# Other slots for the first context, its turns and the next input's passes in the second layer's schedule

## The chip, the cores and the metric

One core of one Trainium2 chip runs the whole program. The metric is the device time of the program in microseconds; lower is better. The core has a matmul engine (TensorE, PE in the profile), VectorE (DVE), ScalarE (ACT), GpSimd (POOL) and SyncE (SP, which here only issues DMAs). Each engine takes its own instructions in order and waits on semaphores that the others raise. PSUM is the memory that matmuls write, SBUF the one that all engines share.

## The reference, cut to what matters

Two layers of an audio tower on x of shape (32, 750, 192). The first layer (token attention with dilation, a gated linear attention, a mixture of experts) leaves h of shape (32, 384, 192). The change is in the second layer, 12 heads of 16 with one quantisation scale for the whole tensor, and an FFN 192 -> 768 -> 192:

```python
def _L1_attn_ref(x, Wq, bq, Wk, bk, Wv, bv, Wo, bo):
    xq = fake_quant_sym8(x)
    Q = (xq @ Wq + bq).reshape(B, N, H, D).transpose(0, 2, 1, 3)
    ...
    logits = jnp.einsum('bhnd,bhmd->bhnm', Q, K)
    attn = integer_approx_softmax(logits)
    ctx = jnp.einsum('bhnm,bhmd->bhnd', attn, V)
    ctx = ctx.transpose(0, 2, 1, 3).reshape(B, N, H * D)
    return ctx @ Wo + bo
def _L1_ffn_ref(x, in_weight, in_bias, out_weight):
    ...
    h = jax.nn.gelu(jnp.einsum('td,hd->th', xt, in_weight) + in_bias, approximate=False)
    out = jnp.einsum('th,ho->to', h, out_weight)
...
h = h + _L1_attn_ref(_layernorm(h, axis=-1), L1_attn_Wq, L1_attn_bq, L1_attn_Wk, L1_attn_bk, L1_attn_Wv, L1_attn_bv, L1_attn_Wo, L1_attn_bo)
h = h + _L1_ffn_ref(_layernorm(h, axis=-1), L1_ffn_in_weight, L1_ffn_in_bias, L1_ffn_out_weight)
```

## The kernel before, in words

The first layer runs until about 1590 us of the span and is not touched. Everything below is the last block of the program, the second layer, which handles the 32 inputs one after the other as a software pipeline written out by hand.

**Work of one input b.** 384 rows are 3 tiles of 128; 12 heads times 3 tiles are 36 score tiles of 128 x 384. They are walked as s = 0..8 and k = 0..3, n = 4s + k. Per score tile there are two matmuls. `scores` (L1911) makes the plain scores, of which VectorE takes the negative row maxima (`maxima`, L2230). One input later `shifted_scores` (L1933) makes them again with the maximum subtracted through three extra rows, and ScalarE turns them into the integer-approximated weights (`weights`, L2122), in 12 buffers. `weigh_values` (L1947) multiplies the four weight tiles of a group s with the values; groups 0-2, 3-5 and 6-8 make contexts j = 0, 1, 2, in two PSUM tiles in turn (`CT`).

**Context.** VectorE transposes a context out of PSUM and takes the reciprocals of its sums (`context_inverse`, L2239 and L2241), multiplies (`context`, L2245), GpSimd splits it in two fp16 parts (`split_context`, L1824, L1826), VectorE turns it (`turn_context`, L2252, output tiles xsT_a, xsT_b, probT for j = 0, 1, 2). With all three turned, PE projects (`project_out`, L1956), VectorE adds the residual (`add_attention`, L2259) and takes the norm's statistics (`norm_statistics`, L2265, L2270), GpSimd the deviation, VectorE normalises (`normalise`, L2276), PE transposes (`norm_transposes`, L1963), ScalarE copies the high parts (`split_high`, L2127, L2129), VectorE subtracts for the low parts (`split_low`, L2282, L2284), PE runs the FFN (`ffn_in`, six pieces through the helper line L348; `ffn_out`, L1979), ScalarE the gelu (`gelu`, L2135), VectorE the last add (`add_ffn`, L2291, three pieces).

**Next inputs.** `quantise(b, 0..3)` on VectorE normalises, scales, clips and rounds an input: pass 0 is three instructions (L2202) of 128 x 192 from one SBUF tile to another, pass 1 is L2207, pass 2 L2210, pass 3 L2213 and L2214. Before pass 0 SyncE has loaded the input (`load_quant`) and GpSimd has copied its statistics (`statistics`, L1774). Queries and keys follow on PE (L1885 to L1887), ScalarE adds biases, GpSimd splits them in fp16 parts (`split`, L1787 a cast, L1789 a difference, three times an input), SyncE writes the parts to DRAM and reads them back as stacked operands. GpSimd also splits the row maxima (`maxima_parts`, L1798 to L1810).

**The step.** `step(b, ...)` stands in each engine's program: shifted scores of b, scores of b+1, queries and keys of b+2, quantising of b+3, attention's end and FFN-in of f = b-1, FFN-out of e = b-2. Each (s, k) issues one shifted and one plain score matmul; behind k = 1 and k = 3 stand the other pieces, in an order written by hand. The two score matmuls use different halves of PE's rows. `S` and `T` are two PSUM buffers each for plain and shifted scores, so a score matmul waits for the maximum (or the weights) of the one two before it; `Q` are two more for all other products. Both plain and shifted matmuls of two k's form a burst. `par_`, the parity of b, picks buffers.

**Order around the change**, step b, before:
- VectorE: s=0 k=3 third inverse of f; s=1 k=1 its context; s=1 k=3 `add_ffn(e, 0)`; s=2 k=1 third turn of f; s=2 k=3 and s=3 k=1 the attention adds and statistics; s=3 k=3 first inverse of b, `add_ffn(e, 1)`; s=4 k=1 first context, first `scale_values` (L2220); s=4 k=3 first turn, `normalise`, `add_ffn(e, 2)`, second `scale_values`; s=5 k=3 `split_low`, pass 0; s=6 k=1 pass 1; s=6 k=3 second inverse; s=7 k=1 second context; s=7 k=3 second turn, pass 2; s=8 k=1 pass 3. In each slot the maximum of that (s, k) comes first.
- PE: `weigh_values` of group s-1 behind k=1 of each s; s=1 k=3 the last of queries and keys, `ffn_out(e, 0)`; s=2 k=3 and s=3 k=1 `project_out`; s=4 `values` in two parts around `ffn_out(e, 2)`; s=5 k=1 `norm_transposes`, which waits for both `scale_values`; nothing behind s=5 k=3; s=6 to 8 the six `ffn_in`. `ffn_in(f, 0)` waits for the low split.

The lines of the code where each of these waits stands:

Of the kernel before, what the change touches and what calls it, by code (L numbers as in the profile page):

```python
# [110 lines left out]
def tower(nc, x, w_a, w_b, we_a, we_b, w_down_e, wq_a, wq_b, w_down0, w_out1, w_o, consts, params, out):  # L111
    B, S, _ = x.shape
# [15 lines left out]
    with ctx:  # L128
# [174 lines left out]
        first = sb("first", [P, NTAB])  # L303
# [1368 lines left out]
        with nc.Block() as block:  # L1672
# [97 lines left out]
            def _(pool):  # L1770
# [49 lines left out]
                def split_context(b, j):  # L1820
                    pool.wait_ge(cx_step.sem, cx_step.nth(b, 2 * j + 2))
                    c32 = ctt[:].rearrange("p (c i) -> p c i", i=2 * DH)[:, :, 0:DH]
                    stand(pool)
                    nc.gpsimd.tensor_copy(cx16[:, :, 0:DH], c32).then_inc(cx_split.sem, 1)  # L1824
                    pool.wait_ge(cx_split.sem, cx_split.nth(b, 2 * j + 1))
                    nc.gpsimd.tensor_tensor(cx16[:, :, DH:2 * DH], c32, cx16[:, :, 0:DH], ALU.subtract).then_inc(cx_split.sem, 1)  # L1826

                def step(b, attn, nxt, n2, n3, f):
                    if attn:
                        maxima_parts(b, 1)  # L1830
                    if f is not None:
                        add_bias(f)
                    if n2:
                        split(b + 2, 0)
                    if f is not None:
                        split_context(f, 2)
                    if n2:
                        for i in range(1, 3):
                            split(b + 2, i)
                    if f is not None:  # L1840
                        deviation(f)
                    if attn:
                        split_context(b, 0)
                    if n3:
                        statistics(b + 3)
                    if nxt:
                        maxima_parts(b + 1, 0)
                    if attn:
                        split_context(b, 1)

                nc.gpsimd.partition_all_reduce(allmax[:], absmax[:, 0:1], P, RMAX).then_inc(allmax_ready.sem, 1)
                statistics(0)
# [9 lines left out]
                for i in range(3):  # L1862
                    split(1, i)
                maxima_parts(0, 0)
                step(0, True, True, True, True, None)
                with pool.Fori(1, B - 3) as b:
                    step(b, True, True, True, True, b - 1)
                for b in range(B - 3, B + 1):
                    step(b, b < B, b + 1 < B, b + 2 < B, b + 3 < B, b - 1)

            @block.tensor
            def _(pe):
# [110 lines left out]
                def step(b, par_, first, attn, nxt, n2, f, e):  # L1983
                    q0, q1 = par_, 1 - par_

                    for s in range(NS):
                        for k in range(4):
# [3 lines left out]
                                scores(b + 1, 1 - par_, s, k)  # L1991
                            if k == 1 and s == 0 and f is not None:
                                weigh_values(f, 1 - par_, NS - 1, False)
                            if k == 1 and s > 0 and attn:
                                weigh_values(b, par_, s - 1, first)
                            if k == 1 and s == 0:
                                if e is not None:
# [196 lines left out]
            def _(dve):  # L2194
# [92 lines left out]
                def add_ffn(e, par_, t, q):  # L2287
                    dve.wait_ge(out_done.sem, out_done.nth(e, t + 1))
                    if t == 0:
                        dve.wait_ge(out_stored.sem, out_stored.before(e))  # L2290
                    nc.vector.tensor_tensor(ho[:, t, :], Q[q][:, 0:D], h4[par_][:, t, :], ALU.add).then_inc(ho_ready.sem, 1)  # L2291

                def step(b, par_, first, attn, nxt, n3, f, e):
                    q0, q1 = par_, 1 - par_
                    for s in range(NS):
                        for k in range(4):
                            if nxt:
                                maxima(b + 1, s, k)
                            if k == 3 and s == 0 and f is not None:
                                context_inverse(f, 1 - par_, 2, False)  # L2300
                            if k == 1 and s == 1 and f is not None:
                                context(f, 2, False)
                            if k == 3 and s == 1 and e is not None:
                                add_ffn(e, par_, 0, q0)
                            if k == 1 and s == 2 and f is not None:
                                turn_context(f, 2, False)
                            if k == 3 and s == 2 and f is not None:
                                add_attention(f, 1 - par_, 0, q0)
                            if k == 1 and s == 3 and f is not None:
                                add_attention(f, 1 - par_, 1, q1)  # L2310
                                norm_statistics(f, 1 - par_)
                            if k == 3 and s == 3:
                                if attn:
                                    context_inverse(b, par_, 0, first)
                                if e is not None:
                                    add_ffn(e, par_, 1, q0)
                            if k == 1 and s == 4:
                                if attn:
                                    context(b, 0, first)
                                if nxt:  # L2320
                                    scale_values(b + 1, 1 - par_, 0, q1)
                            if k == 3 and s == 4:
                                if attn:
                                    turn_context(b, 0, first)
                                if f is not None:
                                    normalise(f, 1 - par_)
                                if e is not None:
                                    add_ffn(e, par_, 2, q0)
                                if nxt:
                                    scale_values(b + 1, 1 - par_, 1, q1)  # L2330
                            if k == 3 and s == 5:
                                if f is not None:
                                    split_low(f, q0)
                                if n3:
                                    quantise(b + 3, 0)
                            if k == 1 and s == 6 and n3:
                                quantise(b + 3, 1)
                            if k == 3 and s == 6 and attn:
                                context_inverse(b, par_, 1, first)
                            if k == 1 and s == 7 and attn:  # L2340
                                context(b, 1, first)
                            if k == 3 and s == 7 and attn:
                                turn_context(b, 1, first)
                            if k == 3 and s == 7 and n3:
                                quantise(b + 3, 2)
                            if k == 1 and s == 8 and n3:
                                quantise(b + 3, 3)

                fill(dve, 32)
                dve.wait_ge(allmax_ready.sem, allmax_ready.nth(0))  # L2350
# [122 lines left out]
```

## Time and profile before

| | us |
|---|---|
| median of 3 runs | 2820.2 (2818.34 to 2820.68) |
| the profiled execution | 2818.38 |
| its span | 2816.6 |
| PE busy | 2417.3 (86%) |
| VectorE busy | 1995.3 (71%) |
| ScalarE busy | 1378.2 (49%) |
| GpSimd busy | 1374.3 (49%) |

Times in the profile are microseconds from the start of the span, durations of one instruction are ns where the view says so. The profiled execution's own time is its span and 1.8 us around it. A matmul's record contains the time in which its columns run through the array, so records of successive matmuls overlap; where PE stands is read from the starts. A line "x3" is a merged run of instructions. A bracket at the end of a row is the engine's idle time before it and who ended it. Names of tiles are those of the storage: xn is also the quantised input, h_even the loaded one, qd a context, cx its fp16 parts, ho the output, ffx the FFN's input.

### The profile page before, as it was taken

How to read it: one execution, taken by the hardware profiler on the slowest of the kernel's cores; microseconds unless marked ns; L12 is line 12 of the kernel's file. 1: busy time of each engine (PE TensorE's matmuls, PEld its weight loads, DVE VectorE, ACT ScalarE, POOL GpSimd, SP SyncE). 2: the span in 40 equal slices, each digit the busy share in tenths (PEclk: the TensorE clock that was granted, in tenths of full speed). 3: DMA queues.
4: the chain of work that ended last, by engine and by line, in shares of the span. 5: the costliest groups of instructions: out<-in, count | busy, mean ns of one | idle time of the engine just before them, and what ended most of it. 6: DMA issues, size and time to landing. Idle time of an engine off the chain costs nothing. (4 is left out here: it accounts for less than half of the span.)

```text
span 2816.6 us, 61887 instructions
## 1 busy us (share of the span) xinstructions
PE 2417.3 (86%) x16840; PEld 1548.0 (55%) x16841; DVE 1995.3 (71%) x5613; ACT 1378.2 (49%) x2800; POOL 1374.3 (49%) x2193
## 2 busy tenths in 40 slices
PE   4699999999999967999900179999999999999998
PEld 3578887878888745777600024444444444444444
DVE  4678888888888732333358478888888888888883
ACT  2333333333433312444323147676666667676664
POOL 1466767777676744666657423333333333333321
PEclk9899999999999988999955579999999999999999
DMA  4354343443334324555468222222222222222210
GB/s 141 96 135 105 96 102 103 100 105 101 105 96 102 92 72 128 136 129 137 120 213 279 90 74 75 76 76 74 73 76 76 74 77 73 77 77 77 76 50 18
DMA packets 389597, 280.49 MB, mean 100 GB/s; under 512 B 205248, under 2 KB 350688, under 8 KB 389408
## 3 DMA queue, kind: packets, MB, share of 16 engines
q1 hardware_dynamic: 363424, 238.63, 32.0%
q0 software_dynamic: 26112, 41.13, 4.5%
q8 instruction: 28, 0.46, 0.1%
q14 instruction: 33, 0.27, 0.0%
HBM read 105.46 MB, written 133.27 MB: 85 GB/s over the span
## 5 line engine op out<-in xcount | busy, mean ns | idle before, releaser
L2122 ACT ACTIVATE big<-ps,cst 128x384 int32<-128x384 f32 x1152 | 602.6, 577 | 220.5 <-PE ps L1933 218.1
L2230 DVE TENSOR_REDUCE negmax<-ps 128x1 f32<-128x384 f32 x1152 | 580.7, 545 | 139.8 <-PE ps L1911 135.4
L348 PE MATMUL ps<-ffx,wa_hi 128*128 128x384 f16 x1152 | 379.1, 330 | 7.5 <-DVE h L1165 5.2
L1947 PE MATMUL ps<-big 128*32 128x384 f32 x2304 | 246.8, 500 | 0.5 <-ACT big L2122 0.4
L938 ACT ACTIVATE silu<-ps 128x384 f32<-128x384 f32 x192 | 94.1, 490 | 264.1 <-PE ps L348 263.8
L810 PE MATMUL ps<-wdown,gu 128*128 128x192 f32 x1152 | 203.7, 328 | 1.8 <-DVE pos_odd L1136 1.1
L1454 DVE TENSOR_TENSOR gu<-ps,stacks 128x512 f32<-128x512 f32 x56 | 58.8, 1049 | 198.7 <-PE ps L1331 198.7
L348 PEld LDWEIGHTS ps<-ffx,wa_hi 128*128 128x128 f16 x1152 | 112.7, 98 | 147.6 <-issue 82.5
L810 PEld LDWEIGHTS ps<-wdown,gu 128*128 128x128 f32 x1152 | 189.8, 191 | 2.4 <-issue 1.2
L348 PE MATMUL ps<-ffx,wb_hi 128*128 128x384 f16 x576 | 188.8, 328 | 0.0
L348 PE MATMUL ps<-ffx,wb_lo 128*128 128x384 f16 x576 | 188.8, 328 | 0.0
L348 PE MATMUL ps<-ffx,wa_lo 128*128 128x384 f16 x576 | 188.8, 328 | 0.0
L1911 PE MATMUL ps<-stacks 48*128 48x384 f16 x576 | 166.6, 343 | 20.7 <-DMA stacks<-parts_scratch 13.3
L1933 PE MATMUL ps<-stacks 64*128 64x384 f16 x576 | 159.3, 331 | 16.8 <-ACT big L2122 11.6
L1798 POOL TENSOR_SCALAR nmf<-negmax 128x24 f32<-128x24 f32 x64 | 17.0, 266 | 320.2 <-DVE negmax L2230 320.2
L1877 PE MATMUL ps<-id,qnat 128*128 128x128 f16 x192 | 17.2, 229 | 181.4 <-DVE qnat L2214 180.8
L1933 PE MATMUL ps<-gu 64*128 64x384 f16 x576 | 157.4, 331 | 14.0 <-ACT big L2122 13.3
L1911 PE MATMUL ps<-gu 48*128 48x384 f16 x576 | 160.5, 332 | 0.3 <-DVE negmax L2230 0.2
L1343 PE MATMUL ps<-wdown_e,gu 128*128 x896 | 156.4, 328 | 2.4 <-issue 2.4
L1343 PEld LDWEIGHTS ps<-wdown_e,gu 128*128 128x128 f32 x896 | 150.2, 192 | 10.6 <-issue 2.7
L1310 POOL DMA_INDIRECT routed_y_scratch<-hid,owner_even x112 | 108.1, 965 | 63.3 <-issue 27.5
L1824 POOL CAST cx<-qd 128x192 f16<-128x192 f32 x96 | 32.9, 343 | 216.3 <-DVE qd L2245 216.3
(356 smaller groups left out, 6277.2 us busy)
## 6 DMA issues: line engine op xcount, KB each, us to landing
big<-routed_y_scratch SPq DMA_DIRECT2D x32, 576.0 KB, 5.0
h_scratch<-h SPq DMA_DIRECT2D x48, 288.0 KB, 4.7
x16a_scratch<-xh SPq DMA_DIRECT2D x32, 288.0 KB, 2.3
h2r<-h_scratch SPq DMA_DIRECT2D x32, 288.0 KB, 4.8
base_scratch<-h SPq DMA_DIRECT2D x32, 288.0 KB
big<-base_scratch SPq DMA_DIRECT2D x32, 288.0 KB, 3.0
h_even<-h_scratch SPq DMA_DIRECT2D x32, 288.0 KB, 2.7
parts_scratch<-decay SPq DMA_DIRECT2D x96, 96.0 KB, 1.8
```

The costliest lines, as they stand in the source:

```text
L348: last = nc.tensor.matmul(out_, w, a, start=i == 0, stop=i == len(terms) - 1)
L810: last = nc.tensor.matmul(D3[:, t, 0:D], gu[:, j, cols(t)], wdown0[:, j, :], start=j == 0, stop=j == HS0 - 1)
L938: nc.scalar.activation(silu[:, i % 2, :], G[i % 2][:, 0:N], ACT.Silu).then_inc(silu_ready.sem, 1)
L1310: nc.gpsimd.indirect_dma_start(yt_dram[:, :], to, y_tile[p][:, c, :], None).then_inc(y_sent[p].sem, 16)
L1343: last = nc.tensor.matmul(Y4[:, t, 0:D], h_tile[p][j][:, cols(t)], wdown_e[:, bass.ds(e + j, 1), :], start=j == 0, stop=j == 1)
L1454: nc.vector.tensor_tensor(fourth(h_tile[p][0]), by_token(UT[p]), by_token(s_tile[p][0]), ALU.mult).then_inc(hid1_ready.sem, 1)
L1824: nc.gpsimd.tensor_copy(cx16[:, :, 0:DH], c32).then_inc(cx_split.sem, 1)
L1911: nc.tensor.matmul(S[n % 2], st_[r, h // 2, cols(s % NT)], st_[r, NG + h // 2, :], start=True, stop=True).then_inc(s_psum.sem, 1)
L1933: nc.tensor.matmul(T[n % 2], st_[r, NG + h // 2, cols(s % NT)], st_[r, h // 2, :], start=True, stop=True).then_inc(sT_psum.sem, 1)
L1947: last = nc.tensor.matmul(ct[k * 32:k * 32 + 32], v1[par_][m][:, at:at + 2 * DH], pT[(4 * s + k) % 12].bitcast(F32), start=m == 0, stop=m ...
L2122: nc.scalar.activation(pT[n % 12], T[n % 2], ACT.Relu, scale=LOG2E * BITS, bias=cst[:, K_QSC:K_QSC + 1]).then_inc(p_ready.sem, 1)
L2230: nc.vector.tensor_reduce(negmax[:, s % NT, h % 2, h // 2:h // 2 + 1], S[n % 2], AX.X, ALU.max, negate=True).then_inc(max_ready.sem, 1)
```

## The change

Four moves, and nothing is computed differently. On VectorE the first inverse goes from s=3 k=3 to s=5 k=1, the first context from s=4 k=1 to s=6 k=1, the first turn from s=4 k=3 to s=6 k=3; the second inverse from s=6 k=3 to s=7 k=1, the second context from s=7 k=1 to s=7 k=3, the second turn from s=7 k=3 to s=8 k=3. The next input's passes go to the list `QUANT`: pass 0 from s=5 k=3 to s=1 k=3 (last in the slot, behind `add_ffn(e, 0)`), pass 1 stays at s=6 k=1, pass 2 from s=7 k=3 to s=7 k=1, pass 3 stays at s=8 k=1. On PE the fifth group's products (`weigh_values` of s-1 = 4) go from behind k=1 of s=5 to behind k=3. On GpSimd the first `split_context` of b goes behind the maxima parts of b+1, and `statistics` is last in the step and one input further ahead (b+4), with one more before the loop.

```diff
--- before.py
+++ after.py
@@ -1825,7 +1825,7 @@
                     pool.wait_ge(cx_split.sem, cx_split.nth(b, 2 * j + 1))
                     nc.gpsimd.tensor_tensor(cx16[:, :, DH:2 * DH], c32, cx16[:, :, 0:DH], ALU.subtract).then_inc(cx_split.sem, 1)
 
-                def step(b, attn, nxt, n2, n3, f):
+                def step(b, attn, nxt, n2, n4, f):
                     if attn:
                         maxima_parts(b, 1)
                     if f is not None:
@@ -1839,14 +1839,13 @@
                             split(b + 2, i)
                     if f is not None:
                         deviation(f)
-                    if attn:
-                        split_context(b, 0)
-                    if n3:
-                        statistics(b + 3)
                     if nxt:
                         maxima_parts(b + 1, 0)
                     if attn:
+                        split_context(b, 0)
                         split_context(b, 1)
+                    if n4:
+                        statistics(b + 4)
 
                 nc.gpsimd.partition_all_reduce(allmax[:], absmax[:, 0:1], P, RMAX).then_inc(allmax_ready.sem, 1)
                 statistics(0)
@@ -1862,11 +1861,12 @@
                 for i in range(3):
                     split(1, i)
                 maxima_parts(0, 0)
+                statistics(3)
                 step(0, True, True, True, True, None)
-                with pool.Fori(1, B - 3) as b:
+                with pool.Fori(1, B - 4) as b:
                     step(b, True, True, True, True, b - 1)
-                for b in range(B - 3, B + 1):
-                    step(b, b < B, b + 1 < B, b + 2 < B, b + 3 < B, b - 1)
+                for b in range(B - 4, B + 1):
+                    step(b, b < B, b + 1 < B, b + 2 < B, b + 4 < B, b - 1)
 
             @block.tensor
             def _(pe):
@@ -1991,7 +1991,7 @@
                                 scores(b + 1, 1 - par_, s, k)
                             if k == 1 and s == 0 and f is not None:
                                 weigh_values(f, 1 - par_, NS - 1, False)
-                            if k == 1 and s > 0 and attn:
+                            if s > 0 and k == (3 if s == 5 else 1) and attn:
                                 weigh_values(b, par_, s - 1, first)
                             if k == 1 and s == 0:
                                 if e is not None:
@@ -2290,6 +2290,8 @@
                         dve.wait_ge(out_stored.sem, out_stored.before(e))
                     nc.vector.tensor_tensor(ho[:, t, :], Q[q][:, 0:D], h4[par_][:, t, :], ALU.add).then_inc(ho_ready.sem, 1)
 
+                QUANT = [(1, 3), (6, 1), (7, 1), (8, 1)]
+
                 def step(b, par_, first, attn, nxt, n3, f, e):
                     q0, q1 = par_, 1 - par_
                     for s in range(NS):
@@ -2309,42 +2311,33 @@
                             if k == 1 and s == 3 and f is not None:
                                 add_attention(f, 1 - par_, 1, q1)
                                 norm_statistics(f, 1 - par_)
-                            if k == 3 and s == 3:
-                                if attn:
-                                    context_inverse(b, par_, 0, first)
-                                if e is not None:
-                                    add_ffn(e, par_, 1, q0)
-                            if k == 1 and s == 4:
-                                if attn:
-                                    context(b, 0, first)
-                                if nxt:
-                                    scale_values(b + 1, 1 - par_, 0, q1)
+                            if k == 3 and s == 3 and e is not None:
+                                add_ffn(e, par_, 1, q0)
+                            if k == 1 and s == 4 and nxt:
+                                scale_values(b + 1, 1 - par_, 0, q1)
                             if k == 3 and s == 4:
-                                if attn:
-                                    turn_context(b, 0, first)
                                 if f is not None:
                                     normalise(f, 1 - par_)
                                 if e is not None:
                                     add_ffn(e, par_, 2, q0)
                                 if nxt:
                                     scale_values(b + 1, 1 - par_, 1, q1)
-                            if k == 3 and s == 5:
-                                if f is not None:
-                                    split_low(f, q0)
-                                if n3:
-                                    quantise(b + 3, 0)
-                            if k == 1 and s == 6 and n3:
-                                quantise(b + 3, 1)
+                            if k == 1 and s == 5 and attn:
+                                context_inverse(b, par_, 0, first)
+                            if k == 3 and s == 5 and f is not None:
+                                split_low(f, q0)
+                            if k == 1 and s == 6 and attn:
+                                context(b, 0, first)
                             if k == 3 and s == 6 and attn:
+                                turn_context(b, 0, first)
+                            if k == 1 and s == 7 and attn:
                                 context_inverse(b, par_, 1, first)
-                            if k == 1 and s == 7 and attn:
+                            if k == 3 and s == 7 and attn:
                                 context(b, 1, first)
-                            if k == 3 and s == 7 and attn:
+                            if k == 3 and s == 8 and attn:
                                 turn_context(b, 1, first)
-                            if k == 3 and s == 7 and n3:
-                                quantise(b + 3, 2)
-                            if k == 1 and s == 8 and n3:
-                                quantise(b + 3, 3)
+                            if n3 and (s, k) in QUANT:
+                                quantise(b + 3, QUANT.index((s, k)))
 
                 fill(dve, 32)
                 dve.wait_ge(allmax_ready.sem, allmax_ready.nth(0))
```

## Rows read from the trace of the kernel before

**Rows 1.** Windows view: stretch, busy us of PE, PEld, DVE, ACT, POOL; clock; DMA
```profile
1700.00:2700.00 1000.00, 962.92 (x7333) 472.49 (x7333) 832.09 (x2050) 703.09 (x1394) 326.44 (x750) 1.00 0.28 75
```

**Rows 2.** PE's line of the output projection, what it waited for: us, times
```profile
  DVE probT L2252: 7.8, 30
```

**Rows 3.** Timeline of VectorE, step 13, around s=1, k=3: start, us, line, idle before
```profile
2117.84 0.36 DVE L2291 TENSOR_TENSOR ho<-ps,xs 128x192 f32<-128x192 f32 x1 [1.66 <-PE ps L1979]
2118.14 1.02 DVE L2230 TENSOR_REDUCE negmax<-ps 128x1 f32<-128x384 f32 x2
```

**Rows 4.** Timeline of PE, step 13, first matmul of the output projection
```profile
2119.70 0.26 PE L1956 MATMUL ps<-xh_even,xsT_a 128*128 128x192 f16 x1
```

**Rows 5.** Timeline of VectorE, step 13, s=3 to s=6
```profile
2125.28 0.57 DVE L2239 STREAM_TRANSPOSE qd<-ps 128x384 f32<-128x384 f32 x1
...
2126.03 0.29 DVE L2291 TENSOR_TENSOR ho<-ps,xs 128x192 f32<-128x192 f32 x1
...
2129.02 0.57 DVE L2252 STREAM_TRANSPOSE xsT_a<-cx 128x384 f16<-128x384 f16 x1
...
2133.34 0.55 DVE L2282 TENSOR_TENSOR ffx<-ps,ffx 128x384 f16<-128x384 f32 x1
...
2134.50 0.96 DVE L2202 TENSOR_SCALAR xn<-h_even,mvq,rstdq 128x192 f32<-128x192 f32 x3
2135.38 1.01 DVE L2230 TENSOR_REDUCE negmax<-ps 128x1 f32<-128x384 f32 x2
```

**Rows 6.** Timeline of PE, step 13, s=4 to s=6
```profile
2127.07 0.33 PE L1933 MATMUL ps<-gu 64*128 64x384 f16 x1
...
2127.58 1.24 PE L1979 MATMUL ps<-wout,hid 128*128 128x192 f32 x6
...
2129.97 0.33 PE L1933 MATMUL ps<-gu 64*128 64x384 f16 x1
...
2130.41 0.85 PE L1947 MATMUL ps<-big 128*32 128x384 f32 x8
2131.19 0.55 PE L1963 MATMUL ps<-cst,xn 128*128 128x128 f32 x3
...
2131.99 0.33 PE L1933 MATMUL ps<-gu 64*128 64x384 f16 x1
...
2133.24 0.32 PE L1933 MATMUL ps<-gu 64*128 64x384 f16 x1 [0.74 <-ACT big L2122]
...
2135.66 0.33 PE L1933 MATMUL ps<-gu 64*128 64x384 f16 x1
...
2136.71 0.34 PE L348 MATMUL ps<-ffx,wa_hi 128*128 128x384 f16 x1
```

**Rows 7.** Timeline of ScalarE, step 13, the first split
```profile
2131.77 0.49 ACT L2127 ACTIVATE ffx<-ps 128x384 f16<-128x384 f32 x1 [0.30 <-PE ps L1963]
```

**Rows 8.** Timelines of GpSimd (steps 13, 14) and VectorE (step 14)
```profile
2118.16 0.92 POOL L1789 TENSOR_TENSOR forget<-qk,forget 128x384 f16<-128x384 f32 x1
...
2134.37 0.24 POOL L1804 TENSOR_TENSOR nmr<-nmf,nm_a 128x24 f32<-128x24 f32 x1
...
2154.06 0.92 POOL L1789 TENSOR_TENSOR forget<-qk,forget 128x384 f16<-128x384 f32 x1
...
2154.16 1.01 DVE L2230 TENSOR_REDUCE negmax<-ps 128x1 f32<-128x384 f32 x2
```

**Rows 9.** Timelines of VectorE and GpSimd where the last stage begins
```profile
1574.57 10.38 DVE L2202 TENSOR_SCALAR xn<-h_even,mvq,rstdq 128x192 f32<-128x192 f32 x3
...
1581.98 2.28 POOL L1857 MEMSET big<- 128x384 f32 x6
```

**Rows 10.** Timelines of GpSimd and VectorE in step 31
```profile
2755.77 1.41 POOL L1780 TENSOR_TENSOR h<-h,par 128x576 f32<-128x576 f32 x1
...
2756.41 0.98 DVE L2245 TENSOR_TENSOR qd<-qd,sinv 128x192 f32<-128x192 f32 x1
```

**Rows 11.** VectorE's line of that product: ns min/median/max
```profile
L2245 DVE TENSOR_TENSOR qd<-qd,sinv x96: 344/348/985, 1663.8 to 2787.4; 128x192 f32<-128x192 f32 x96
```

## The prediction

> **What bounds the kernel now.** I read the page first: the change touches only the last stage, from about 1640 us on, so the rest of the span is fixed. The windows view shows TensorE (PE) busy 963 of 1000 us there, VectorE 832, ScalarE 703 [rows 1]. No engine is at its limit everywhere. Each step does 36 pairs of score matmuls, two pairs at a time ("a burst"), and behind each burst one piece of other work. Scores for the next input go through two PSUM buffers that VectorE empties with a maximum, shifted scores through two that ScalarE empties, and PE takes its queue in order. So a step lasts as long as PE's queue plus the places where PE waits, and I walk the queue place by place. I took step 13; the same row of step 14 comes 36.02 us later (2154.16 against 2118.14) [rows 3, 8]. A burst that waits for nothing takes 0.44 us (2129.97 to 2130.41), the products of a group 0.78 (2130.41 to 2131.19) [rows 6]. Places that matter:
> (a) s=2, k=3: PE waits for the third context's turn: in 30 steps of 32 what ended last before the output projection was VectorE's turn [rows 2]. It stands behind two maxima that start at 2118.14, and the projection starts at 2119.70 [rows 3, 4], 1.56 later: 0.94 for the maxima, 0.57 for the turn (as at 2129.02 [rows 5]) and 0.05 to PE. VectorE is the limit here.
> (b) s=5, k=3: nothing stands behind this burst. It starts at 2131.99, the next at 2133.24 [rows 6]: 1.25 us, 0.81 more than a free one. The wait is for ScalarE, 0.74 us by the row; its two splits, begun at 2131.77 [rows 7], stand ahead of the weights.
> (c) s=6, k=3: 2135.66 to 2136.71, 1.05 us, 0.61 too many [rows 6]. VectorE is late: its low split starts at 2133.34, the next input's first pass at 2134.50, and only at 2135.38 the maxima [rows 5].
>
> **The change, part by part.** Times without a group are worked out from these rows, with the same spacings.
> 1. First pass of the next input, from s=5 to s=1, k=3. It stands behind the add of the FFN piece in VectorE's queue. That add waits for PE until 2117.84, so the 1.7 us in which VectorE idles before it stay unused [rows 3], and the maxima of s=2, which started at 2118.14 [rows 3], come after three passes: 0.88 us (2134.50 to 2135.38 [rows 5]). Behind them wait the turn and, through it, the projection at (a); everything after starts 0.88 later. Price +0.88.
> 2. The first context's inverse leaves s=3: 0.75 (2125.28 to 2126.03). VectorE then no longer holds back the scores of s=4, k=3; that burst took 0.51 (2127.07 to 2127.58 [rows 6]) against 0.43 or 0.44 for a free one: gain 0.08.
> 3. The turn leaves s=4, k=3 (0.57 at 2129.02). The second scaling of values stood behind it and now hangs on PE alone; PE is 0.80 late, starts the matmuls for it at 2130.43, and I estimate its start at 2130.92, its end at 2131.33.
> 4. The fifth group's products leave the burst of s=5, k=1. The norm transposes, at 2131.19 behind them [rows 6], now wait for that scaling: 2131.38, only 0.19 late instead of 0.80. But ScalarE's weights of s=5 were moved by 0.80 too; its split starts at 2132.19 against 2131.77 [rows 7], 0.42 late. The products (0.78) fill the hole at (b) and cost nothing: cover is ScalarE's split and first weights, and without it they would cost 0.78. After (b) PE is 0.42 late: gain 0.38.
> 5. The inverse, 0.75, now comes at s=5 ahead of the maxima of k=2, so the low split starts at 2133.86 and ends about 2134.99. Its reader on PE comes at 2135.16: 0.1 us of room. The first pass is gone, the maxima of s=6 start at 2135.02 instead of 2135.38, the hole (c) closes although PE comes in 0.42 late: PE leaves it 0.20 early. Gain 0.62.
> 6. Context, second pass, turns and the second context at s=6 to s=8: VectorE comes out of s=6 0.36 earlier than before and waits for PE's FFN pieces from there on; that wait covers pieces of at most 0.75, and without it each costs its length. GpSimd's splits of the contexts, moved behind the maxima parts, end near 2137.4, the turn reads them at 2137.6. SyncE's load for the fourth input ahead is issued where it was, 10 us before its new use; GpSimd's statistics wait for the third pass at s=7 and stand last. I take nothing for all of these.
> Sum without what follows: +0.88 - 0.08 - 0.38 - 0.62 = -0.20 a step.
> 7. What the first pass meets on GpSimd. At s=1, k=3 GpSimd runs the last difference of the next input's split: 2118.16, 0.92 us; in step 14 it starts at 2154.06, before VectorE's maxima at 2154.16, in step 13 after them by 0.02 [rows 8]. The trace shows both engines in each other's way. The very first three such passes took 10.38 us instead of 0.96, from 1574.57 to 1584.95, as GpSimd's memsets ran to 1584.26 [rows 5, 9]: in effect they began when the memsets ended. A VectorE product from SBUF with a median of 0.348 once took 0.98 when a GpSimd add of 1.41 us had begun at 2755.77 [rows 10, 11]: it got through 0.14 before the add's recorded end. So in steps like 14 the passes start near 2154.84 instead of 2154.16: +0.68. In steps like 13 pass one goes first; if GpSimd gets in before pass two, the rest waits until 2119.12 and the maxima start at about 2119.7 instead of 2119.02: +0.70. If VectorE keeps its turn through all three passes, nothing. Bounds per step: 0 to +0.70. I take +0.70 in both kinds, because a 0.92 us operation is nearest to rows 10, and a pass is only a third of the wait; but the upper end is less sure than 1 to 6.
> At the old place GpSimd's small operations lay beside the passes (0.24 us from 2134.37 [rows 8]) and three passes still took 0.96 [rows 5]. The Trainium skill's page "SBUF — State Buffer", section "Who interferes with whom", says that a VectorE operation in a two-port mode and a GpSimd operation exclude each other for the whole instruction, the later one blocking fully. Read to the letter with the recorded spans, it would have made those passes at the old place longer by what was left of 0.24 us, which the trace does not show; by it the new place costs one whole difference in steps like 14 and, since it names the instruction as the unit, also in steps like 13.
> Total per step -0.20 + 0.70 = +0.50. It applies where there is a first pass and an FFN add: steps 2 to 28, 27 of them: +13.5. Steps 29 to 31 have no first pass, keep gain 4 and lose about 0.46 each: -1.4. Steps 0 and 1 have no such add: nothing. Sum +12.
>
> **Time.** The profiled execution took 2818.4 us, its span 2816.6; the median is 2820.2, 1.8 above it. 2818.4 + 12 = 2830.4, on the median's scale 2832.
>
> **Rivals.** *GpSimd does not matter* (the passes at the new place take 0.96 as at the old one [rows 5]): 27 x -0.20 - 1.4 = -6.8, 2813. This is the faster case. Its mechanism is the hole at s=5, k=3 filled and VectorE relieved at s=6; it decides when the collision costs under about 0.2 a step. For it: small operations cost nothing. Against it: 10.38 and 0.98 us. *Collision in every second step* (VectorE keeps its turn when first): 27 x -0.20 + 13 x 0.70 - 1.4 = +2.3, 2822.5, no change. For it: the 0.02 us by which VectorE leads in step 13, and memsets issued back to back that never let VectorE in. *Low split as new wait*: the 0.1 us of room at point 5 is used up, and the hole at (c) reopens by up to the 0.75 of the inverse: up to 27 x 0.3 = +8 on either case.
>
> **How the numbers follow.** What can be told from no change is about 0.2%, 5.6 us: faster is under 2814.6, slower over 2825.8. Forecast (both kinds of steps) 0.45, with the low split's extra on top 0.07: slower. Every second step 0.24, no change, a part of it over the line with the low split. GpSimd doesn't matter 0.20, of which a quarter ends within 0.2%; the rest, 0.04, spreads. Faster 0.20, same 0.28, slower 0.52. The range takes in the three main cases with their errors of about 0.1 us a step: 2812 to 2837; the likeliest case alone is 2828 to 2837.
>
> **What would show it.** In the changed profile: the group of first passes (L2202 before, three of them 0.96 us) with single ones stretched to near 1 us; the wait for the turn at the projection larger by 0.9 (rival) or 1.6 (forecast) us in step 13's place; the 0.74 us wait before s=6 gone from PE; the maxima at s=6 within 0.4 us of their scores. Passes at 0.96 for three refute point 7. If the projection is not later by at least 0.8 us, point 1 is wrong.

## The result and the profile after

The changed kernel takes 2834.65 us (median of 5 runs, 2831.58 to 2837.19), the kernel before beside it 2820.68 (5 runs, 2818.34 to 2822.02): 14.0 us more, ratio 1.0051 with a 95% interval of 1.0036 to 1.0066. That is slower, as forecast (2832).

The step has become longer. The first rows are PE's first transposes (L1877, of the quantised input) in steps 2, 13 and 28 of the kernel before, the second fence shows the same of the changed one:

```profile
1714.53 0.51 PE L1877 MATMUL ps<-id,qnat 128*128 128x128 f16 x6
...
2110.68 0.51 PE L1877 MATMUL ps<-id,qnat 128*128 128x128 f16 x6
...
2650.53 0.51 PE L1877 MATMUL ps<-id,qnat 128*128 128x128 f16 x6
```

```profile
1723.40 0.51 PE L1877 MATMUL ps<-id,qnat 128*128 128x128 f16 x6
...
2124.05 0.51 PE L1877 MATMUL ps<-id,qnat 128*128 128x128 f16 x6
...
2670.22 0.51 PE L1877 MATMUL ps<-id,qnat 128*128 128x128 f16 x6
```

26 steps take 936.00 us before and 946.82 after: 36.00 and 36.42 us a step, +0.42 where +0.50 was forecast.

Step 13 on VectorE after (step 14's passes at the end), then on GpSimd in both steps:

```profile
2131.21 0.36 DVE L2291 TENSOR_TENSOR ho<-ps,xs 128x192 f32<-128x192 f32 x1 [1.66 <-PE ps L1979]
2131.49 1.67 DVE L2202 TENSOR_SCALAR xn<-h_even,mvq,rstdq 128x192 f32<-128x192 f32 x3
2133.07 1.01 DVE L2230 TENSOR_REDUCE negmax<-ps 128x1 f32<-128x384 f32 x2
2134.01 0.56 DVE L2252 STREAM_TRANSPOSE probT<-cx 128x384 f16<-128x384 f16 x1
...
2146.20 0.57 DVE L2239 STREAM_TRANSPOSE qd<-ps 128x384 f32<-128x384 f32 x1
...
2148.43 0.55 DVE L2284 TENSOR_TENSOR ffx<-ps,ffx 64x384 f16<-64x384 f32 x1
2149.01 1.02 DVE L2230 TENSOR_REDUCE negmax<-ps 128x1 f32<-128x384 f32 x2
...
2167.99 1.51 DVE L2202 TENSOR_SCALAR xn<-h_even,mvq,rstdq 128x192 f32<-128x192 f32 x3
```

```profile
2131.55 0.92 POOL L1789 TENSOR_TENSOR forget<-qk,forget 128x384 f16<-128x384 f32 x1
...
2167.89 0.92 POOL L1789 TENSOR_TENSOR forget<-qk,forget 128x384 f16<-128x384 f32 x1
```

The idle time before the FFN add is unchanged (1.66, [rows 3]); the passes stand behind it. They take 1.67 and 1.51 us instead of 0.96 [rows 5]. By the starts on record VectorE is first in step 13 (2131.49, GpSimd's difference 2131.55) and the difference in step 14 (2167.89 before 2167.99). Both kinds are stretched, and in both it is the first of the three instructions alone that is; the timeline of a window that holds only its first moment gives it by itself (the two behind it take 0.37 us each as ever):

```profile
2131.49 1.09 DVE L2202 TENSOR_SCALAR xn<-h_even,mvq,rstdq 128x192 f32<-128x192 f32 x1
...
2167.99 0.93 DVE L2202 TENSOR_SCALAR xn<-h_even,mvq,rstdq 128x192 f32<-128x192 f32 x1
```

The maxima of s=2 follow at 2133.07.

PE in step 13 after, from the projection to the second FFN piece:

```profile
2133.68 0.33 PE L1911 MATMUL ps<-stacks 48*128 48x384 f16 x1 [0.88 <-DVE negmax L2230]
...
2134.62 0.26 PE L1956 MATMUL ps<-xh_even,xsT_a 128*128 128x192 f16 x1 [0.15 <-DVE probT L2252]
...
2145.49 0.54 PE L1963 MATMUL ps<-cst,xn 128*128 128x128 f32 x3 [0.17 <-DVE big L2220]
...
2146.29 0.33 PE L1933 MATMUL ps<-gu 64*128 64x384 f16 x1
...
2146.72 0.85 PE L1947 MATMUL ps<-big 128*32 128x384 f32 x8
2147.67 0.32 PE L1933 MATMUL ps<-gu 64*128 64x384 f16 x1
...
2150.09 0.33 PE L1933 MATMUL ps<-gu 64*128 64x384 f16 x1
...
2150.53 0.34 PE L348 MATMUL ps<-ffx,wa_hi 128*128 128x384 f16 x1
```

The bracket at 2133.68 is new: a score matmul waits 0.88 us for the maxima. The hole before s=6 is filled by the products (2146.72), and no wait for ScalarE stands at 2147.67, where the same matmul of the kernel before had 0.74 [rows 6]. The burst of s=6, k=3 takes 0.44 us (2150.09 to 2150.53) where it took 1.05. Over the whole stage, PE's waits in the changed kernel and then in the kernel before (us in total, times, longest):

```profile
PE ps L1911 <- DVE negmax L2230: 28.5, 41, 1.0
...
PE ps L1933 <- ACT big L2122: 3.2, 8, 0.6
```

```profile
PE ps L1933 <- ACT big L2122: 24.8, 38, 0.9
...
PE ps L1911 <- DVE negmax L2230: 2.9, 7, 1.0
```

So the wait of the shifted scores for ScalarE went from 24.8 to 3.2 us, and that of the plain scores for the maxima grew from 2.9 to 28.5. VectorE's busy time rose from 1995.3 to 2027.0 us although its instructions are the same: the time for which it is held up stands in its records as work.

### The profile page after: what moved, and what is told of

The parts are those of the page before. It is cut to its first block and busy times, and to the rows that moved or that the text cites. A ratio compares the mean times of both kernels' runs of the same rounds, so it can differ in the third digit from the quotient of the medians.

```text
span 2835.4 us, 61859 instructions
## 1 busy us (share of the span) xinstructions
PE 2416.2 (85%) x16840; PEld 1547.8 (55%) x16841; DVE 2027.0 (71%) x5613; ACT 1376.7 (49%) x2800; POOL 1378.2 (49%) x2193
## 5 line engine op out<-in xcount | busy, mean ns | idle before, releaser
L1877 PE MATMUL ps<-id,qnat 128*128 128x128 f16 x192 | 17.2, 229 | 186.6 <-DVE qnat L2214 186.4
L1157 DVE TENSOR_TENSOR gu<-ps,silu 128x384 f32<-128x384 f32 x192 | 106.2, 553 | 41.9 <-ACT silu L938 26.4
```

The costliest lines, as they stand in the source:

```text
L1157: nc.vector.tensor_tensor(gu[:, i, :], U[i % 2][:, 0:N], silu[:, i % 2, :], ALU.mult).then_inc(hid_ready.sem, 1)
```

## The experiments

All differences below are to the kernel before, timed beside it on the same chip. The length of a step is worked out as above, from PE's first transposes of steps 2 and 28.

| kernel | us, median | before beside it | ratio (95%) | a step, us |
|---|---|---|---|---|
| pass ahead of the add | 2803.55 | 2826.22 | 0.9919 (0.9902 to 0.9935) | 35.13 |
| pass back at s=5 | 2816.39 | 2826.22 | 0.9964 (0.9952 to 0.9977) | 35.59 |
| pass alone | 2855.67 | 2826.22 | 1.0104 (1.0087 to 1.0120) | 37.02 |
| 191 columns | 2839.66 | 2826.22 | 1.0044 (1.0027 to 1.0061) | 36.48 |
| pass at s=2 | 2809.06 | 2823.62 | 0.9952 (0.9935 to 0.9969) | 35.40 |
| products back | 2850.94 | 2823.62 | 1.0104 (1.0087 to 1.0122) | 36.95 |
| products alone | 2821.33 | 2823.62 | 0.9995 (0.9985 to 1.0004) | 35.92 |
| GpSimd waits | 2818.03 | 2823.62 | 0.9980 (0.9970 to 0.9989) | 35.77 |
| ahead, and GpSimd waits | 2795.14 | 2824.79 | 0.9895 (0.9878 to 0.9911) | 34.93 |
| before, pass ahead | 2814.28 | 2824.79 | 0.9963 (0.9949 to 0.9977) | 35.62 |

**Pass ahead of the add.** Is it the pass's position behind a wait that costs?

```diff
+                            if k == 3 and s == 1 and n3:
+                                quantise(b + 3, 0)
                             if k == 3 and s == 1 and e is not None:
                                 add_ffn(e, par_, 0, q0)
...
-                            if n3 and (s, k) in QUANT:
+                            if n3 and (s, k) in QUANT[1:]:
```

> The changed kernel with one edit: the first pass of the next input still in the slot s=1, k=3 of VectorE, but ahead of the FFN add instead of behind it. Theory (the price is the pass standing behind a wait, in front of the maxima): the passes start about 1.7 us earlier, in VectorE's wait for PE. They meet a GpSimd cast and a difference there, so three of them may take 1.5 to 2.1 us instead of 0.96 and delay the add by 0 to 0.3 us. The projection then starts within 0.3 us of its old place after the quantised input's transposes (9.0 us, against 10.6 in the changed kernel), a step lasts 34.9 to 35.2 us instead of 36.4, and the time is 2792 to 2803 us. Rival (the context's later slots cost, not the pass): the projection moves up but the time stays above 2825 us, as VectorE is late at s=5 and s=6.

It takes 22.7 us less than the kernel before, 35.13 us a step. Step 13 on VectorE, then PE's projection:

```profile
2111.74 2.14 DVE L2202 TENSOR_SCALAR xn<-h_even,mvq,rstdq 128x192 f32<-128x192 f32 x3
2113.80 0.34 DVE L2291 TENSOR_TENSOR ho<-ps,xs 128x192 f32<-128x192 f32 x1
...
2106.31 0.51 PE L1877 MATMUL ps<-id,qnat 128*128 128x128 f16 x6
...
2115.61 0.26 PE L1956 MATMUL ps<-xh_even,xsT_a 128*128 128x192 f16 x1 [0.15 <-DVE probT L2252]
```

The passes are even longer here (2.14 us, as each of the three meets an operation of GpSimd's: a cast, a difference, a cast), but they lie in VectorE's wait and delay the add by about 0.3 us only; the projection starts 9.30 us after the step's transposes (2106.31), against 9.02 before and 10.57 in the changed kernel. The rival, that the context's later slots cost, falls: they are all still in this kernel.

**Pass back at s=5.** `QUANT = [(5, 3), (6, 1), (7, 1), (8, 1)]`, everything else as changed.

> The changed kernel with the first pass back at s=5, k=3, behind the low split; every other move stays. Theory: the projection starts at its old place, the 0.08 and the 0.38 to 0.46 us of points 2 and 4 are kept, but VectorE comes to the maxima of s=6 only 0.33 us earlier than in the kernel before, so the hole at s=6, k=3 stays open and a step gains 0.33 us: 2808 to 2812 us. Rival (the moves of the context cost something themselves): no faster than the kernel before, 2820 us or more.

9.8 us less than before, 35.59 us a step against an expected 35.67. The moves without the pass are a gain. The hole at s=6, k=3 is open, as expected; step 13, PE's first two FFN pieces:

```profile
2137.10 0.34 PE L348 MATMUL ps<-ffx,wa_hi 128*128 128x384 f16 x1
...
2139.14 0.34 PE L348 MATMUL ps<-ffx,wa_hi 128*128 128x384 f16 x1
```

2.04 us lie between them, where the kernel before has 1.97 and the changed kernel 1.35 (2149.18 to 2150.53).

**Pass alone.** The kernel before with pass 0 behind the add of s=1, k=3, nothing else on VectorE, PE or ScalarE moved.

```diff
                             if k == 3 and s == 1 and e is not None:
                                 add_ffn(e, par_, 0, q0)
+                            if k == 3 and s == 1 and n3:
+                                quantise(b + 3, 0)
...
-                                if n3:
-                                    quantise(b + 3, 0)
```

> The kernel before with the first pass alone moved to s=1, k=3 behind the FFN add (and GpSimd's statistics taken one input further ahead, as it needs). Theory: +0.88 and +0.63 to 0.70 before the projection, -0.61 because the hole at s=6, k=3 closes: +0.9 to +1.0 us a step and 1.9 us in step 1, 2846 to 2850 us, slower than the whole change. Rival (the pass's move is what gains at s=6 and the rest of the change is idle): 2835 us as the whole change.

29.5 us more, 15.5 more than the whole change costs. Two of its 26 steps are 1.6 us longer than their like, for another reason (last section), which is 3 us of it. The passes take 1.66 us in step 13, as in the changed kernel, and the projection starts 10.57 us after that step's transposes (those at 2126.70): the price is the pass's, and the rest of the change wins a part of it back.

**191 columns.** Does the stretching go when the passes can't take a faster mode?

```diff
-                            last = nc.vector.tensor_scalar(qx[:, t, :], h1[:, t, :], mvq[:, t, 0:1], rstdq[:, t:t + 1],
+                            last = nc.vector.tensor_scalar(qx[:, t, 0:D - 1], h1[:, t, 0:D - 1], mvq[:, t, 0:1], rstdq[:, t:t + 1],
```

> The changed kernel; each instruction of the first pass works on 191 of the 192 columns, so the last column of every tile isn't normalised anew. 
A miss. Steps 13 and 14 on VectorE:

```profile
2134.18 1.67 DVE L2202 TENSOR_SCALAR xn<-h_even,mvq,rstdq 128x191 f32<-128x191 f32 x3
...
2170.68 1.51 DVE L2202 TENSOR_SCALAR xn<-h_even,mvq,rstdq 128x191 f32<-128x191 f32 x3
```

The passes take 1.67 and 1.51 us, and the kernel is 13.4 us above the one before, as the whole change (its step is 36.48 instead of 36.42 us because one of the 26 is 1.6 us longer, see the last section). The expectation rested on an odd width taking the mode away, and nothing supports that. The Trainium skill's page "VectorE: DVE Perf Modes", section "What auto-detection actually checks", asks for a two-port mode that the outermost dimensions longer than one be both even, or equal for source and destination, and here both have 191, so by that page the mode stays; the trace, with no pass faster or slower than at 192, agrees. The run tells nothing against GpSimd as the cause, and whether the passes stand in such a mode no run here shows; a later run takes GpSimd's operation away.

**Pass at s=2.** `QUANT = [(2, 1), (6, 1), (7, 1), (8, 1)]`: behind the third turn, when GpSimd has ended.

> The changed kernel with the first pass at s=2, k=1, behind the third turn and ahead of the maxima of k=2. Theory: it stands neither before the turn nor beside a GpSimd operation (GpSimd ends its difference 0.5 us earlier), so three passes take 0.96 us and the projection starts at its old place, 9.0 us; the maxima of s=2, k=2 come 0.88 us late, which delays PE at s=3 by 0.4 to 0.5 us. With the gains of 1.08 us behind it a step takes 35.3 to 35.5 us: 16 to 22 us below the kernel before. Rival (any first pass ahead of s=3 costs its full 0.88 us): a step of 35.8 us, 6 us below the kernel before at most.

35.40 us a step, in the middle of what was expected; 14.6 us below the kernel before, 1.4 less than the 16 expected. Step 13:

```profile
2119.52 0.57 DVE L2252 STREAM_TRANSPOSE probT<-cx 128x384 f16<-128x384 f16 x1
2120.01 0.92 DVE L2202 TENSOR_SCALAR xn<-h_even,mvq,rstdq 128x192 f32<-128x192 f32 x3
...
2111.12 0.51 PE L1877 MATMUL ps<-id,qnat 128*128 128x128 f16 x6
...
2120.15 0.26 PE L1956 MATMUL ps<-xh_even,xsT_a 128*128 128x192 f16 x1
```

The passes take 0.92 us and the projection starts at 9.03. The same instructions, begun 8.89 instead of 7.44 us after the step's transposes, behind the turn and behind GpSimd's difference, turn a loss of 14 us into a gain of 14.6.

**Products back.** `if k == 1 and s > 0 and attn: weigh_values(b, par_, s - 1, first)` in the changed kernel.

> The changed kernel with the fifth group's products back behind k=1 of s=5. Theory: the norm transposes come 0.5 us later, ScalarE's split with them, and the hole after s=5, k=3 is there again with 0.4 us more on the step: 36.8 us, 25 to 29 us above the kernel before. Rival (VectorE's relief at s=6 makes all of the gain): same as the whole change, 14 us above the kernel before.

27.3 us more than before; most steps take 36.76 and 36.90 us, 0.41 above the changed kernel, and two take 1.6 us more. The move of the products is worth 0.41 us a step where it stands (0.38 forecast).

**Products alone** on the kernel before.

> The kernel before with the fifth group's products alone moved to behind k=3 of s=5. Theory: the transposes wait for the second scaling of values, which VectorE ends only 0.1 us earlier than they started, and VectorE is still late at s=6, k=2 and 3: 0 to 3 us below the kernel before, no change. Rival (the hole of 0.8 us is worth its length): 10 us or more below.

35.92 us a step, 2.3 us less, ratio 0.9995 with 1 inside its interval: no change that can be told. Alone, the hole's 0.81 us is worth 0.08: the products have left, but the transposes then wait for VectorE's scaling (0.68 us in step 13), and VectorE is still late at s=6.

**GpSimd waits.** The changed kernel; GpSimd starts the third part of its split only when VectorE's pass 0 is done.

```diff
                         for i in range(1, 3):
+                            if i == 2 and n3:
+                                pool.wait_ge(xq_ready.sem, xq_ready.nth(b + 3, 1))
                             split(b + 2, i)
```

> The changed kernel; GpSimd waits with the third part of its split of the next input until VectorE's first pass is done, so nothing of GpSimd's runs beside it. The run with 191 columns left the passes at 1.51 and 1.66 us, so an odd width does not part the two engines; this one takes GpSimd's operation away. Theory (what stretches the passes is GpSimd's 0.92 us difference): three passes take 0.96 us in both kinds of steps, a step 35.75 to 35.85 us, 1 to 6 us below the kernel before. Rival (the passes are slow at this place whatever GpSimd does): 1.5 us and more again, 13 us above the kernel before.

Step 13 on VectorE and GpSimd (VectorE's and PE's lines are two further down here, L2204 is the pass):

```profile
2117.78 0.95 DVE L2204 TENSOR_SCALAR xn<-h_even,mvq,rstdq 128x192 f32<-128x192 f32 x3
...
2119.00 0.50 POOL L1787 CAST forget<-qk 128x384 f16<-128x384 f32 x1 [1.69 <-DMA parts_scratch<-qk_min]
2119.58 0.91 POOL L1789 TENSOR_TENSOR forget<-qk,forget 128x384 f16<-128x384 f32 x1
```

The passes are back at 0.95 us, a step takes 35.77 us (35.75 to 35.85 expected), and the kernel is 5.6 us faster than the one before. Against the changed kernel that is 0.65 us a step: the collision was this large and GpSimd's operation its cause. GpSimd does its last difference about 1.8 us later in the step, and that costs nothing visible. The first pass still stands behind the wait here, with no collision: the projection starts 9.86 us after step 13's transposes, 0.84 later than before.

**Ahead, and GpSimd waits.** Both: pass 0 ahead of the add, GpSimd waiting with the second and third part.

> The changed kernel with the first pass ahead of the FFN add (as in the first experiment) and GpSimd waiting with the second and third part of its split until that pass is done. Theory: three passes back at 0.96 us, all inside VectorE's wait for PE, so the add starts as PE allows (7.2 us after the transposes, against 7.5 with the passes at 2.1 us) and the projection at 9.0 to 9.3: a step of 34.8 to 35.0 us, 28 to 34 us below the kernel before. What GpSimd loses, about 1 us, stays without effect, as it has nothing to do until the norm's deviation. Rival (GpSimd's delay reaches PE through the stored parts and the stacked operands): a step above 35.1 us, no better than the first experiment's 22 us.

Step 13 on VectorE, GpSimd and PE:

```profile
2111.72 0.95 DVE L2204 TENSOR_SCALAR xn<-h_even,mvq,rstdq 128x192 f32<-128x192 f32 x3
2113.46 0.36 DVE L2293 TENSOR_TENSOR ho<-ps,xs 128x192 f32<-128x192 f32 x1 [0.80 <-PE ps L1981]
...
2112.94 0.50 POOL L1787 CAST qk_min<-silu 128x384 f16<-128x384 f32 x1 [1.12 <-DMA parts_scratch<-decay]
...
2106.30 0.51 PE L1879 MATMUL ps<-id,qnat 128*128 128x128 f16 x6
...
2115.33 0.26 PE L1958 MATMUL ps<-xh_even,xsT_a 128*128 128x192 f16 x1
```

The passes (0.95 us) lie wholly in VectorE's wait, of which 0.80 us is left; the projection starts at 9.03, its place in the kernel before. 34.93 us a step, 29.7 us less than the kernel before, ratio 0.9895 (0.9878 to 0.9911). This version beats both kernels.

**Before, pass ahead.** The kernel before with pass 0 alone moved ahead of the add.

> The kernel before with only the first pass moved, to s=1, k=3 ahead of the FFN add. Theory: +0.2 to 0.3 us at the projection, -0.61 us because the hole at s=6, k=3 closes, and nothing else: a step of 35.6 to 35.7 us, 8 to 12 us below the kernel before. The other moves of the change are then worth 0.5 us a step on top (the first experiment's 35.13). Rival (without the moved context and products PE gains nothing at s=6, as the hole only moves to the next burst): 0 to 3 us below.

35.62 us a step, 10.5 us less. Against the first experiment (35.13) the other moves of the change are worth 0.49 us a step.

## Why the prediction was right

The prices and the gains are there where they were forecast; the way in which the collision strikes in every second step was not as described, and a part of the agreement of the totals is luck. By its steps, in step 13, with starts counted from the step's first transposes (2110.68 before, 2124.05 after):

| | before | after | difference | forecast |
|---|---|---|---|---|
| projection | 9.02 | 10.57 | +1.55 | +0.88 + 0.70 = +1.58 |
| norm transposes | 20.51 | 21.44 | +0.93 | +0.19 + 0.70 = +0.89 |
| first burst of s=6 | 22.56 | 23.62 | +1.06 | +0.42 + 0.70 = +1.12 |
| second FFN piece | 26.03 | 26.48 | +0.45 | -0.20 + 0.70 = +0.50 |

- Point 1 (the pass behind a wait, +0.88): shown by the pair that differs in it with no collision in either, "GpSimd waits" and "ahead, and GpSimd waits": 35.77 - 34.93 = 0.84. They also differ in which part of the split GpSimd holds back, which had no effect to be seen.
- Points 2 to 5 (gains of 1.08): 36.00 - 34.93 = 1.07 in "ahead, and GpSimd waits", which has them with neither price. The parts aren't independent: the products alone gave 0.08, in the changed kernel 0.41; the hole at s=6, k=3 closes as soon as pass 0 leaves s=5 (0.38 a step with the pass alone moved ahead, net of about 0.3 for its delayed add) and is open with the pass back.
- Point 5's rival, the low split as a new wait, stayed away: the split's second part ends at 2148.98 (2149.01 is the start of what stands behind it), the FFN piece starts at 2149.18, after the products, without a bracket. The room was there, 0.2 rather than 0.1 us.
- Point 6 (nothing for the rest) is not tested part by part; the sums close without it.
- Point 7 (the collision, 0 to +0.70, taken as +0.70 in both kinds): 0.71 in steps like 13 and 0.55 in steps like 14, from the passes' rows; 0.65 a step from the pair "changed, GpSimd waits". The rival "every second step" falls: in steps like 13 VectorE's record begins 0.06 us before GpSimd's, and it is held up all the same. But the mechanism given for these steps was wrong. It let pass one go through and held up pass two; the trace shows pass one itself at 1.09 us and the other two at 0.37. That this too comes to about 0.70 is luck in the account of it, for either way the hold ends with GpSimd's difference. In steps like 14 the price was 0.68 by rows 10 and is 0.55, since the held pass ends 0.12 us after GpSimd's record and not 0.24 as worked out from that product.
- The sum over steps: 26 x 0.42 = 10.8 us from step 2 to 28. Steps 0 and 1, costed at nothing, were mis-sized: from the transposes of step 1 to those of step 2 it takes 36.13 instead of 34.27 us. There is no FFN add in step 1, but the passes stand before the turn just the same, beside more of GpSimd's work (2.11 us for three, at 1693.54). How much of the 1.86 us is theirs stays open: with the pass back at s=5 this step takes 36.37 us, with the pass alone 34.91, and TensorE's mean granted clock in it is 0.93 before, 0.90 after, 0.85 and 0.92 in these two. From the transposes of step 28 to the end it takes 0.9 us less, against 1.4 forecast.
- The stage as a whole grew by 11.8 us in the profiled execution, against 12 forecast. That this is so close is luck in part: the 27 steps gave about 2 us less than their 13.5, and step 1 the 1.86 that the forecast put at nothing. The span grew by 18.8, since the first layer, whose code is the same, ended 7 us later: the first transposes start at 1587.0 before and at 1594.1 after. Among the profiled executions of the experiments that start lies between 1587.5 and 1594.5, whatever the kernel. Medians of 5 runs differ by 14.0 (by the interval 10 to 19), so how much of the 2 us between 11.8 and 14.0 is the change's is open.
- The chance of a faster kernel, 0.20, is slightly more than its parts give: 0.15 from "GpSimd doesn't matter" and at most the 0.04 that spreads.

## What to carry to other kernels

In an engine's queue an operation that nobody waits for goes ahead of an instruction that waits, not behind it: 0.96 us of work behind a wait of 1.66 us cost 0.84 us a step, ahead of it almost nothing. Before a VectorE pass between SBUF tiles is moved, look at what GpSimd does at the new place, and read the price from any stretched row of the trace. A hole on PE is worth what its latest feeder allows: the same product move gave 0.08 us in one schedule and 0.41 in the other.

## What the runs showed of the hardware that was not expected

**A held instruction ends 0.11 to 0.12 us after GpSimd's record, and turns are taken per instruction.** Counted record by record from 1640 us on, 300 instructions of pass 0 in eight of these kernels take more than 0.42 us instead of 0.37, and every one of them ends 0.11 to 0.12 us after the record of a GpSimd cast or difference of 128 x 384: in step 13 of the changed kernel the instruction at 2132.58, the difference at 2132.46. The same 0.11 stands behind the memsets of [rows 9], where the first instruction alone takes 9.80 us and VectorE isn't let in between eight memsets. It also fits the old place, where small operations cost nothing: GpSimd's 0.24 us from 2134.37 [rows 8] end 0.27 us before the first instruction's own end at 2134.88, so nothing is left to wait for.

That a VectorE run of three instructions, once first, keeps GpSimd out was a rival of the prediction. It does not. With the pass at s=2, the second of three is held in step 1, VectorE's row above GpSimd's:

```profile
1694.29 1.07 DVE L2202 TENSOR_SCALAR xn<-h_even,mvq,rstdq 128x192 f32<-128x192 f32 x1
...
1694.33 0.91 POOL L1789 TENSOR_TENSOR forget<-qk,forget 128x384 f16<-128x384 f32 x1
```

Here and in step 13 VectorE's record begins 0.04 and 0.06 us before GpSimd's and VectorE still waits. Where it begins 0.2 us or more before a cast or a difference of 128 x 384, once or twice early in the stage of these eight kernels, its instruction keeps its length (0.36 to 0.42 us). Who gets the turn at a lead in between, the records of these large operations don't show.

**TensorE's clock fell after the longer waits, in some steps.** In the kernel with the products back two of 26 steps are 1.6 us longer. The windows view around one of them (columns as in [rows 1]):

```profile
2460.00:2464.00 4.00, 4.00 (x31) 2.52 (x32) 1.60 (x4) 2.59 (x5) 3.76 (x7) 1.00 0.30 103
2464.60:2466.80 2.20, 1.14 (x6) 0.40 (x6) 2.20 (x7) 1.52 (x4) 0.00 (x0) 1.00 0.27 67
2467.00:2470.00 3.00, 3.00 (x24) 1.52 (x21) 1.75 (x5) 0.80 (x2) 0.00 (x0) 0.50 0.41 126
2471.00:2475.00 4.00, 4.00 (x32) 2.47 (x29) 3.48 (x12) 1.79 (x4) 1.11 (x2) 1.00 0.00 0
```

PE was busy 1.14 of 2.20 us while it waited for the maxima and the turn; then the granted clock was 0.50, the lower of the two levels, 1.2 GHz, in the next 3 us shown, and 1.00 again behind. The projection's matmuls show it one by one:

```profile
2467.17 0.36 PE L1956 MATMUL ps<-xh_even,probT 128*128 128x192 f16 x1
2467.33 0.36 PE L1957 MATMUL ps<-xh_odd,probT 128*128 128x192 f16 x1
```

They start 0.16 us apart, 0.08 at the full clock. The Trainium skill's page "TensorE: Matmul & The Clock Gate", section "What's actually happening", tells that TensorE runs at 1.2 or 2.4 GHz by its recent activity, and this trace agrees. The pass alone met it twice as well, and the 191 columns once: busy 1.13 of 2.20 us, then a granted clock of 0.50 from 1808.3 to 1811.5. The changed kernel has as long a wait in every step (busy 1.17 of 2.20 us in step 13) and shows 1.00 from 1725 to 2610 in its profiled execution, so the same schedule may or may not be hit; whether this makes up the spread of its runs isn't known. That the wait is what lowers the clock is argued from what stands before it, not shown by a run. The forecast had no term for it.
